# A state-space scan with routed experts: fewer rows of g by DMA, expert layers loaded apart, 14 pairs of expert tiles per block

### What is the reference?

```python
def step(h, inp):                      # S: over 1024 positions, 256 channels, 64 states
    dt, b, xt, c = inp                 # dt: softplus of a projection; b, c: projections
    dA = jnp.exp(dt[:, :, None] * A)
    h = dA * h + dt[:, :, None] * b[:, None, :] * xt[:, :, None]
    y = jnp.einsum('bdn,bn->bd', h, c)
    return (h, y)
...
return (y + x * D_param) @ out_proj_w.T
...
# M: each token goes to 6 of 64 experts
shared = relu2(x2d @ w_up_shared) @ w_down_shared
route_w = _route(x2d, gate_w, gate_bias)
h = jnp.einsum('th,ehi->tei', x2d, w1_experts)
a = relu2(h) * route_w[:, :, None]
routed = jnp.einsum('tei,eih->th', a, w2_experts)
return shared + routed
```

### Which lines change?

Four parts. (1) g rows come by DMA for one tile in four, in two slots, and by ScalarE's copies for two in four, in four slots; both halves of a copied tile are now spread and copied in the same step, and TensorE puts the second spread in the middle of that step's part of y. (2) The two layers of an expert are loaded apart, the second layer's weights of pair m and the first layer's of pair m + 1 in the same step, each on semaphores of its own. (3) The expert numbers for pair m + 1 are read before the waits, and inputs, weights and results go through two buffers, not three. (4) A block holds 14 pairs of expert tiles, not 15; the second layer of the last pair no longer falls on the block's last step.

```diff
-MPI = 15
-MBUF = 3
+MPI = 14
+MBUF = 2
...
-NGS = 4
+NGS = 2
...
-        XG = sb("XG", [P, MBUF, 2, D])
-        WE = sb("WE", [P, MBUF, 2, 2 * INTER + D])
+        XG = sb("XG", [P, 2, 2, D])
+        WE = sb("WE", [P, 3, 2, 2 * INTER + D])
...
-        YO = sb("YO", [P, MBUF, 2, D])
+        YO = sb("YO", [P, 3, 2, D])
...
-        gslot = [X[:, 4 * n:4 * n + 4, :].rearrange("p a d -> p (a d)") for n in range(NGS)]
+        xrows = [X[:, 4 * n:4 * n + 4, :].rearrange("p a d -> p (a d)") for n in range(4)]
+        gslot = xrows[0:NGS]
+        aslot = [GS[:, 0, :], GS[:, 1, :], xrows[2], xrows[3]]
...
-        s_we = [sem(f"experts_loaded{b}") for b in range(MBUF)]
+        s_w1 = [sem(f"first_layers_loaded{b}") for b in range(MBUF)]
+        s_w2 = [sem(f"second_layers_loaded{b}") for b in range(MBUF)]
...
         def by_dma(it, c):
 
             if isinstance(it, int):
-                return sum(not vector_tile(i) and i % 2 == 0 for i in range(it * SL + c))
-            return (it - PRE) * (SL // 2) + (c + 1) // 2
+                return sum(not vector_tile(i) and i % 4 == 0 for i in range(it * SL + c))
+            return (it - PRE) * (SL // 4) + (c + 3) // 4
 
         def by_act(it, c):
 
             if isinstance(it, int):
-                return sum(not vector_tile(i) and i % 4 == 1 for i in range(it * SL + c))
-            return (it - PRE) * (SL // 4) + (c + 2) // 4
+                return sum(not vector_tile(i) and i % 4 in (1, 2) for i in range(it * SL + c))
+            return (it - PRE) * (SL // 2) + c // 4 * 2 + max(c % 4 - 1, 0)
 
         def dma_slot(c):
-            return c // 2 % NGS
+            return c // 4 % NGS
 
         def act_slot(c):
-            return c // 4 % 2
+            return c // 4 * 2 % 4 + c % 4 - 1
...
         def g_rows_dma(it, c):
-            return on_gpsimd(it, c) and c % 2 == 0
+            return on_gpsimd(it, c) and c % 4 == 0
 
         def g_copy_act(it, c):
-            return on_gpsimd(it, c) and c % 4 == 1
+            return on_gpsimd(it, c) and c % 4 in (1, 2)
...
-        def copy_step(i, k):
-
-            return {(NPRE + 1, 0): 28, (NPRE + 1, 1): 29, (NPRE + 5, 0): 30}.get((i, k), i - 8 + 2 * k)
+        def copy_step(i):
+
+            return {NPRE + 1: 28, NPRE + 2: 29, NPRE + 5: 30}.get(i, i - 8 if i % 4 == 1 else i - 7)
 
         def copies(it, s):
 
             n = it * SL + s if isinstance(it, int) else 3 * SL + s
-            return [(k, i - n + s) for i in range(n, n + 10) for k in range(2)
-                    if NPRE <= i < LATE and i % 4 == 1 and copy_step(i, k) == n]
+            return [i - n + s for i in range(n, n + 10)
+                    if NPRE <= i < LATE and i % 4 in (1, 2) and copy_step(i) == n]
...
-            def load_weights(m, par):
-                es = [sp.value_load(emap[0:1, bass.ds(m * 2 + u, 1)], min_val=0, max_val=EXPERTS - 1)
-                      for u in range(2)]
+            def experts_of(m):
+                return [sp.value_load(emap[0:1, bass.ds(m * 2 + u, 1)], min_val=0, max_val=EXPERTS - 1)
+                        for u in range(2)]
+
+            def load_first(es, par):
                 for u in range(2):
-                    sp.dma_start(WE[:, par, u, :],
-                                 w_exp[bass.ds(es[u], 1)].rearrange("e p n -> (e p) n")).then_inc(s_we[par], 16)
+                    sp.dma_start(WE[:, par, u, 0:2 * INTER],
+                                 w_exp[bass.ds(es[u], 1), :, 0:2 * INTER].rearrange("e p n -> (e p) n"))\
+                        .then_inc(s_w1[par], 16)
+
+            def load_second(es, par):
+                for u in range(2):
+                    sp.dma_start(WE[:, par, u, 2 * INTER:],
+                                 w_exp[bass.ds(es[u], 1), :, 2 * INTER:].rearrange("e p n -> (e p) n"))\
+                        .then_inc(s_w2[par], 16)
...
-                        n = by_gpsimd(it, c - 2 * NGS)
+                        n = by_gpsimd(it, c - 4 * NGS)
                         sp.wait_ge(xs_stored, 16)
-                        if not isinstance(n, int) or it * SL + c - 2 * NGS >= NPRE:
+                        if not isinstance(n, int) or it * SL + c - 4 * NGS >= NPRE:
                             sp.wait_ge(u_pool, n + 3)
                         load_g(it + c // SL, c % SL)
...
                         i = s // 2
                         m = (it - PRE) * MPI + i
                         if i < MPI:
+                            es = experts_of(m) if i == 0 else ahead
+                            ahead = experts_of(m + 1)
                             sp.wait_ge(moe_L2, m + (i == 0))
-                            load_weights(m + 1, (i + 1) % MBUF)
+                            load_second(es, i % MBUF)
                             if i:
-                                sp.wait_ge(moe_T, m)
-                            load_inputs(m + 2, (i + 2) % MBUF)
-                        for j in ((i - 2,) if i < MPI else (i - 2, i - 1)):
-                            if j >= 0:
-                                sp.wait_ge(moe_out, m - i + j + 3)
-                                sp.dma_start(yg_d[bass.ds((m - i + j) * 2 * P, 2 * P), :].rearrange("(u p) d -> p u d", p=P),
-                                             YO[:, j % MBUF, :, :]).then_inc(s_mo[j % MBUF], 16)
+                                sp.wait_ge(moe_L1, m)
+                            load_first(ahead, (i + 1) % MBUF)
+                            sp.wait_ge(moe_T, m + 1)
+                            load_inputs(m + 2, i % MBUF)
+                        j = i - 2
+                        if j >= 0:
+                            sp.wait_ge(moe_out, m - i + j + 3)
+                            sp.dma_start(yg_d[bass.ds((m - i + j) * 2 * P, 2 * P), :].rearrange("(u p) d -> p u d", p=P),
+                                         YO[:, j % MBUF, :, :]).then_inc(s_mo[j % MBUF], 16)
...
-                        rows = gslot[dma_slot(c)] if g_rows_dma(it, c) else GS[:, act_slot(c), :]
+                        rows = gslot[dma_slot(c)] if g_rows_dma(it, c) else aslot[act_slot(c)]
...
-                    for k, c in copies(it, s):
-                        act.wait_ge(ga_bcast, 2 * by_act(it, c) + k + 1)
-                        if k == 0 and not (isinstance(it, int) and it * SL + c - 8 < NPRE):
-                            act.wait_ge(u_pool, by_gpsimd(it, c - 8) + 3)
-                        nc.scalar.copy(GS[:, act_slot(c), 512 * k:512 * k + 512], ps[:, 5, :]).then_inc(g_copied, 1)
-                    if moe and s == SL - 1:
-                        outputs(it, m - 1, MPI - 1)
+                    for c in copies(it, s):
+                        for k in range(2):
+                            act.wait_ge(ga_bcast, 2 * by_act(it, c) + k + 1)
+                            if k == 0 and isinstance(it, int) and it * SL + c - 8 < NPRE:
+                                act.wait_ge(xs_stored, 16)
+                            elif k == 0:
+                                act.wait_ge(u_pool, by_gpsimd(it, c - 8) + 3)
+                            nc.scalar.copy(aslot[act_slot(c)][:, 512 * k:512 * k + 512], ps[:, 5, :]).then_inc(g_copied, 1)
...
                     if s % 2 == 1:
-                        for k, c in copies(it, s):
-                            bcast_ga(it, c, k)
+                        for c in copies(it, s):
+                            bcast_ga(it, c, 0)
...
-                        pe.wait_ge(s_we[(i - 1) % MBUF], (base + i - 1 - (i - 1) % MBUF) // MBUF * 32 + 32)
+                        pe.wait_ge(s_w1[(i - 1) % MBUF], (base + i - 1 - (i - 1) % MBUF) // MBUF * 32 + 32)
...
-                    if not (isinstance(F, int) and F < 0) and s % GRP in YPART:
-                        y_rows(F, (s // GRP * GRP - GRP) % SL, *YPART[s % GRP])
-                    if moe and s == SL - 1:
-                        second_layer(base + MPI - 1, (MPI - 1) % MBUF, base + MPI)
+                    outputs_now = not (isinstance(F, int) and F < 0) and s % GRP in YPART
+                    first, last = YPART.get(s % GRP, (0, 0))
+                    if outputs_now:
+                        y_rows(F, (s // GRP * GRP - GRP) % SL, first, (first + last) // 2)
+                    if s % 2 == 1:
+                        for c in copies(it, s):
+                            bcast_ga(it, c, 1)
+                    if outputs_now:
+                        y_rows(F, (s // GRP * GRP - GRP) % SL, (first + last) // 2, last)
                     if not beyond(it, s + GLEAD) and two_g(it, s + GLEAD):
                         bcast_g(it, s + GLEAD, 0)
                     if s % 2 == 0:
-                        for k, c in copies(it, s):
-                            bcast_ga(it, c, k)
+                        for c in copies(it, s):
+                            for k in range(2):
+                                bcast_ga(it, c, k)
 
             def second_layer(m, par, copied):
 
                 pe.wait_ge(moe_sq, m + 1)
```

(10 more changed lines are left out.)

### Where does the old version spend its time?

How to read it: one execution, slowest core, us unless ns; L and a number is a source line. 1 busy time by engine, 2 the same in 40 slices (tenths; PEclk the granted TensorE clock), 3 DMA queues, 4 the chain that set the end, 5 groups by cost and what they waited for, 6 DMA issues and landing times. The chain is left out here.

```text
span 1137.6 us, 21512 instructions
## 1 busy us (share of the span) xinstructions
PE 763.6 (67%) x6823; PEld 480.2 (42%) x6824; DVE 928.8 (82%) x842; ACT 566.3 (50%) x847; POOL 575.7 (51%) x391
## 2 busy tenths in 40 slices
PE   1677862035559887988789788878778887433335
PEld 1634441002226554655466455555545554111124
DVE  5579975899999887977888787878879788999973
ACT  0213145523347765866676576767767675222100
POOL 4002067776036455645565455555555456677720
PEclk9689886556658998988888898989999997656568
DMA  9991026843139898999898899989897999333332
GB/s 339 340 340 39 0 73 219 281 171 105 31 82 250 247 280 224 262 262 269 205 278 245 227 253 263 262 218 267 256 263 204 263 266 287 98 105 102 97 95 98
DMA packets 190415, 232.22 MB, mean 204 GB/s; under 512 B 51169, under 2 KB 146786, under 8 KB 190050
## 3 DMA queue, kind: packets, MB, share of 16 engines
q1 hardware_dynamic: 181090, 205.61, 62.8%
q0 software_dynamic: 9216, 25.18, 7.1%
HBM read 153.52 MB, written 77.07 MB: 203 GB/s over the span
## 5 line engine op out<-in xcount | busy, mean ns | idle before, releaser
L949 DVE TENSOR_TENSOR_SCAN H<-ps,U 128x1024 f32<-128x1024 f32 x256 | 582.4, 2284 | 77.4 <-ACT ps L674 75.1
L674 ACT ACTIVATE ps<-ps,Acur 128x1024 f32<-128x1024 f32 x256 | 279.1, 1090 | 263.1 <-PE ps L1113 262.8
L577 POOL TENSOR_TENSOR U<-X,B 128x1024 f32<-128x1024 f32 x100 | 237.2, 2372 | 311.6 <-DMA X<-g_d 207.7
L1113 PE MATMUL ps<-PK,sel 24*128 24x512 bf16 x824 | 157.7, 453 | 222.5 <-DVE H L949 118.8
L1102 PE MATMUL ps<-H,CB 128*32 128x128 f32 x4096 | 244.1, 396 | 8.2 <-DVE H L949 5.7
L1102 PEld LDWEIGHTS ps<-H,CB 128*32 128x32 f32 x4096 | 147.9, 132 | 88.2 <-issue 31.8
L1113 PEld LDWEIGHTS ps<-PK,sel 24*128 24x128 bf16 x824 | 41.7, 94 | 330.3 <-issue 281.2
L1171 PE MATMUL ps<-XT,WE 128*128 128x128 f32 x720 | 106.8, 295 | 37.6 <-DMA WE<-w_exp_dram 37.4
L577 POOL TENSOR_TENSOR U<-GS,B 128x1024 f32<-128x1024 f32 x50 | 118.8, 2376 | 10.0 <-DVE H L949 6.1
L1171 PEld LDWEIGHTS ps<-XT,WE 128*128 128x128 f32 x720 | 98.5, 205 | 55.5 <-issue 41.9
L608 POOL DMA_INDIRECT WE<-yg_d,slot x96 | 93.7, 976 | 39.4 <-issue 23.2
(11 more groups left out here) (146 smaller groups left out, 647.8 us busy)
## 6 DMA issues: line engine op xcount, KB each, us to landing
X<-g_d SPq DMA_DIRECT2D x200, 256.0 KB, 5.0
WE<-w_exp_dram SPq DMA_DIRECT2D x182, 256.0 KB, 3.8
xg_d<-CB SPq DMA_DIRECT2D x23, 1024.0 KB, 11.3
XG<-xg_d SPq DMA_DIRECT2D x92, 256.0 KB, 4.9
yg_d<-YO SPq DMA_DIRECT2D x90, 256.0 KB, 5.0
PK<-pk_d SPq DMA_DIRECT2D x64, 128.0 KB, 4.8
pk_d<-GS SPq DMA_DIRECT2D x16, 256.0 KB, 3.6
X<-x_dram SPq DMA_DIRECT2D x4, 512.0 KB, 5.7
```

The costliest lines, as they stand in the source:

```text
L577: nc.gpsimd.tensor_tensor(U[:, c % 4, :], rows, B2[:, b * L:(b + 1) * L], ALU.mult).then_inc(u_pool, 1)
L674: nc.scalar.activation(a_tile(c), a_tile(c), ACT.Exp, scale=Acur[:, b, pair:pair + 1]).then_inc(a_ready, 1)
L949: V.tensor_tensor_scan(H[:, (s // GRP % 2) * GRP + s % GRP, :], a_tile(s), U[:, s % 4, :], 0.0, ALU.mult, ALU.add).then_inc(scan_done, 1)
L1113: return mm(ps[:, bank, :], sel[32 * g:32 * g + ROWS, c % SUB, :], PK[32 * g:32 * g + ROWS, c // SUB % NPK, :], start=True, stop=True)
```

### How long did it take before?

| | |
|---|---|
| time, median of 3 runs | 1139.03 us (1137.08 to 1142.73) |
| profiled execution | 1139.4 us, its span 1137.6 us |
| VectorE (DVE) busy | 928.8 us, 82% |
| TensorE (PE) matmuls busy | 763.6 us, 67% |
| GpSimd (POOL) busy | 575.7 us, 51% |
| ScalarE (ACT) busy | 566.3 us, 50% |
| SyncE's DMA queue (q1) | 205.61 MB, 62.8% of the 16 engines' span |

### Did it help?

Run time went up by 5.0%.

The changed kernel took 1196.12 us (median of 10 runs, 1187.0 to 1202.47) against 1138.22 us for the kernel before on the same chip: a ratio of 1.0497, 95% interval 1.0463 to 1.053, so about 58 us slower, beyond the far end of the forecast's range (1136 us). The profiled execution took 1193.11 us with a span of 1191.3 us.

The account below looks back on a forecast made before the run. It took the six middle blocks to be held by TensorE, late with the next decay's spread because of waits for loads. Load waits -45 us, fewer pairs -6 us and copy waits +10 us gave -41 us: 1098 us, between 1070 and 1136.

Parts of the forecast that it names:

- the size of that wait: Copied tiles in the six middle blocks: TensorE's second spread waits for ScalarE's first copy, 0.1 us for each of 96, +10 us.
- The forecast's way to the other side: Spread waits 0.6 us in all 96 tiles (+58 us), two thirds of load waits stay (-24 us): about 1167 us; slower: 0.13.
- what the waits for loads meant: Middle blocks: TensorE's 57.5 us of load waits in 480; a little over half goes with the bytes moved, -45 us.
- DMA bytes fell by a fifth a block: Middle blocks: half the g row loads and one pair fewer per block take about 24 of 118.6 MB, a fifth.
- ScalarE's added copies: Middle blocks: about 50 more tiles copied in two halves of 0.599 us, 60 us of work, mostly in steps with room.
- cost little: Two buffers in place of three cost little, as loads still start nearly two pairs ahead; no size given.
- -6 us: Six pairs of expert tiles fewer shorten six stretches by about 1 us each.

### Why was the prediction wrong?

The forecast was 41 us faster, 1098 us; the kernel became 58 us slower, 1196.12 against 1138.22 us.

**The main cause of the slowdown is a wait of TensorE for ScalarE's copy.** Both halves of a copied tile are spread into one bank of PSUM, the memory that TensorE writes its results to, and the change put both into one step. ScalarE reaches the first copy only behind a 1.09 us Exp, so TensorE stands still in front of the second spread, and the next decay's spread, the Exp and the scan stand behind it. In 480 us of the middle blocks TensorE's matmuls waited 45.1 + 18.2 = 63.3 us for these copies, 0.90 us for each of 70 tiles, and a block took 109.9 us, not 102.4. With the changed kernel's second half moved to the next step, and the same number of spreads, copies and transfers, the wait was 16.4 us in 480, the block 102.1 us and the kernel 1152.83 us; with the second spread merely moved from the middle to the end of the step's part of y (its matmuls that sum the states), the wait was 34.0 us in 480, the block 104.0 us and the kernel 1153.42 us. So some 43 of the 58 us are this wait. It may be worth more by itself, since in both of these kernels SyncE, the engine that issues the transfers, was what the blocks ran into next.

**The step that failed first: the size of that wait.** The forecast named the wait and put it at 0.1 us a tile, +10 us. It was 0.90 us a tile, 87 us of TensorE's time for 96 tiles, of which 43 us came back in the kernel's time when it shrank. The profile before had the parts: an Exp of 1.09 us and a copy of 0.6 us on ScalarE against half a part of y, about 1.2 us, on TensorE. The forecast's way to the other side, 0.6 us in every tile and 1167 us, was this mechanism, and still too small.

**The step that failed second: what the waits for loads meant.** The forecast let TensorE's 57.5 us of waits for weights and inputs shrink with the bytes moved, -45 us, and so took them for slow transfers (the DMA engines were 89.4% busy). TensorE's waits did go, all of them. But where TensorE is hardly held by the copies the gain does not appear: the changed kernel with the halves in two steps moves a fifth fewer bytes a block than the kernel before (20.1 against 25.3 MB) and took 1.0% longer (ratio 1.0099, 1.0065 to 1.0133). The loads were late because SyncE issued them late, as the run below shows. In the kernel before, a block of 102.4 us held 54.5 us of SyncE's issues, 24.6 us of its register work, 19.2 us of short gaps between its instructions and 4.0 us at the turn of the loop. It waited for other engines 2.2 us in 480 (SPq is SyncE's own queue):

```profile
SPq L481 <- ACT YO L715: 2.2, 5, 1.0
```

The direct test: with each weight load of the kernel before issued as two of 64 partitions, the same bytes took 1286.48 us, 12.7% more (ratio 1.1271, 1.1228 to 1.1315), while the DMA engines were busy for 72.1% of the time in place of 89.4%.

So the change gave SyncE nothing. It took away 16 g issues a block and added 28 weight issues, less those of one pair: 118 issues in place of 109. Without the turn of the loop and other waits SyncE's own work was 98.3 us a block before, 102.3 us in the changed kernel and 97.9 us in the changed kernel with the halves in two steps. There SyncE again waited for others only 0.8 us in 480, while GpSimd waited 115.1 us for g rows and ScalarE 29.0 us for stores: the waits for late issues had moved to other engines.

The kernel before with the g rows of the change alone (part 1), the halves in two steps and the weight loads whole, has 94 issues a block; its blocks took 96.3 us and the kernel 1109.92 us, faster than before (ratio 0.9725, 0.9682 to 0.9768). It moves 21.2 MB a block, more than the 20.1 MB of the changed kernel with the halves in two steps, which was slower than before. So loading the layers apart spent the issues that the copied g rows had saved. This pair of kernels also differs in the buffers and the number of pairs; the kernel with each load issued in two differs from the one before in the issues alone.

The Trainium skill, page "Perfetto Trace Analysis", section What "DMA-bound" means, names two main cases, the DMA engines or the sequencer that issues, beside one that it calls unlikely, and sees the second in an issuing track that is solid with DMA slices. The run with each load issued in two agrees that the sequencer can be the limit. In the kernel before the track was not solid with DMA slices, though: SyncE's issues took 54.5 of 102.4 us, and the register work, the gaps and the turn of the loop filled the rest.

**Each part alone was slower than all together.** The g rows of the change alone (part 1, both halves in one step) took 1207.49 us, with 63.0 us of the wait for the copies in 480. Why it is some 10 us above the changed kernel no run separates; it has 15 pairs a block, not 14. The loads, buffers and 14 pairs alone (parts 2 to 4) took 1217.93 us, by SyncE: 134 issues and 111.8 us of its own work in blocks of 115.1 us. Together they do not add, since SyncE's 102.3 us run beside the 109.9 us that the copies set.

**What was right, and what stays open.** DMA bytes fell by a fifth a block, as forecast, and ScalarE's added copies as such cost little: the same number of them, spread over the steps, is in the kernel that was faster than before. Two buffers in place of three and six pairs fewer were not tried by themselves, so the forecast's "cost little" and -6 us are not shown. The 29.0 us that ScalarE waits for stores in the changed kernel with the halves in two steps have no counterpart in the faster kernel, which has three buffers. About 12 us by which the former was still slower than the kernel before are not explained: its TensorE still waits 16.4 us in 480 for copies, SyncE has no slack, and its profiled blocks were no longer than before.

### What carries over to other kernels?

A wait for a load that landed some 4 us after its issue, though it could have been issued long before, was a wait for the issue: look whether the engine that issues ever waits for anybody, and count its register work and the gaps as well as its DMA slices. In this kernel fewer bytes alone gained nothing and each issue had its price; a change that halves the size of loads and doubles their number gives away what fewer loads elsewhere have saved. Where two spreads of one step share a bank, what counts is not the length of the copy between them but the whole of what the copying engine does ahead of it.

### What did the runs show of the hardware?

An issue of a 256 KB load of weights over 128 partitions took SyncE 352 ns (median), one of half of it over 64 partitions 469 ns. Half the bytes over the same 128 partitions, as in the changed kernel's loads of second layers, took 350 ns:

```profile
L442 SPq DMA_DIRECT2D WE<-w_exp_dram x118: 332/350/1586, 425.2 to 878.0; - x118
```

Neither half the bytes nor half the partitions made an issue of these loads cheaper.

The Trainium skill, page "DMA: Bandwidth & Descriptors", section Rules for kernel authors, advises one transfer of 128 partitions in place of two over disjoint halves, because the halves share the same DMA engines. The runs agree with the advice, at a price of 12.7%, but here the loss came from the issues, with the DMA engines less busy than before.
